# A second token tile of a selective scan's input: from scaled and transposed to a product with a diagonal of B

## The chip, the cores and the metric

One core of one Trainium2 chip runs the whole program. The metric is the device time of one execution in microseconds (us); the lower the better. The median of three runs of the kernel before is 910.09 us (909.96 to 910.84).

## The reference, cut to what matters

A layer of four parts on 16 sequences of 256 tokens, model width 128, each part on a layer-normed input and with a residual: causal attention, a routed feed-forward with 8 experts, a Mamba block with its own dense feed-forward, and the routed feed-forward once more. The change lies in the Mamba block's selective scan. With 256 inner channels d and N = 16 states n, for every token t:

```
delta     = softplus(dt @ w_dt + b_dt)                 # [t, d]
deltaA    = exp(delta[..., None] * A)                  # [t, d, n]
deltaBu   = delta[..., None] * Bc[:, :, None, :] * xm[..., None]
h         = deltaA[t] * h + deltaBu[t]                 # over the tokens of a sequence
y[t]      = (h * Cc[t][None, :]).sum(-1)
```

The input of the scan for state n is therefore du[t, d] * B[t, n], with du = delta * xm.

## The kernel before, in words

The stage of the scan works channel by channel: partitions are channels (two blocks b of 128), the free axis is tokens. The 4096 tokens are cut into NG = 8 groups of G = 512 tokens (two sequences), a group into GT = 4 tiles of 128 tokens. One **step** m = 16 g + n does state n of group g, for both blocks at once, so there are STEPS = 128 steps. The order of the work is written out by hand: each engine has a loop over m, and semaphores tie the loops together.

What one step takes, engine by engine:

- **ScalarE (ACT)**, in its loop at L826: `decayed(m)` makes deltaA by two exponentials of 128x510 (L809) into one of two `decay` buffers, waiting for scan m-2 to free it (`c_h`). Then `scaled(m+1)` (L784) scales the transposed du (`duT`, tokens on partitions) by B, one copy of 128x256 for each of the tiles k = 0, 1, 2, with B as a scale per partition (L792). It writes `dBuT[m % 2]`, which is `wfold` or `dBuT1`, after TensorE has done with step m-1 there (`c_dBu`), and raises `c_scaled`.
- **VectorE (DVE)**, at L1306: `scan(m)` (L1289) runs the recurrence over 128x1024 straight from PSUM (`decay_ps`) and the decay buffer. `scaled_last(m+2)` (L1279) then makes a diagonal matrix of B for the fourth tile, from the identity in PSUM, into `diagB`.
- **TensorE (PE)**, at L1720: `turned_dBu(m)` fills `decay_ps[m % 2]`. It transposes the scaled tiles 0, 1, 2 (two blocks each, so six transposing products, L1654). The fourth tile isn't scaled by ACT at all: its unscaled transposed du lies in `dBuT[g % 2][:, 3]`, and a true product with `diagB` scales and turns it in one (two products, L1659). It waits for `c_scaled`, `c_scaled_last` and, for the PSUM buffer, scan m-2. Then `summed(m-3)` (L1672) turns h * C of three steps before into banks 0 and 1, eight transposing products that accumulate over n.
- **GpSimd (POOL)**, at L608: h * C of each step, 128x1024 (L611); SyncE loads the row of C for it.

Once in a group some other work goes between the steps. `turned_du(g+1, k)` at n = 8, 10, 12, 14 turns du of the next group: two transposing products (L1638) and one copy on ACT (L774, or L772 for k = 3). `turned_y(g-1)` at n = 2 copies the finished sums of the group before out of banks 0 and 1 with two ACT copies of 128x512 (L781, L782); ACT waits for `c_y` of that group's last state, which PE raises in its own step n = 2. `y_of(g-1, b)` at n = 4 and 6 is a product with 512 columns (L1684) and four transposing ones (L1686) on PE, and `gated(g-1, b)` follows it on VectorE (L1296) behind the scans n = 4 and 6. Group 0 has no group before it, so seven groups have these.

On VectorE the order is scan(m), scaled_last(m+2), a gate if there is one, scan(m+1). TensorE takes its instructions in order: what stands behind a long `y_of` waits for it.

Of the kernel before, what the change touches and what calls it, by code (L numbers as in the profile page):

```python
# [5 lines left out]
P = 128  # L6
ALU = mybir.AluOpType
ACT = mybir.ActivationFunctionType
# [39 lines left out]
def hybrid_kernel(nc, x_in, qk, ov, ln1_g, ln1_b, w_in, w_conv, b_conv, w_xproj, w_dt, b_dt, A_log, Dp, w_out,  # L48
# [10 lines left out]
    NB = DI // P  # L59
    N = A_log.shape[1]  # L60
# [3 lines left out]
    G = 512  # L64
    NG = T // G
    GT = G // P
# [9 lines left out]
    with ExitStack() as ctx:  # L76
        def sb(name, shape, dt=F32):
            return ctx.enter_context(nc.sbuf_tensor(name, shape, dt))

        def sem(name):  # L80
            return ctx.enter_context(nc.semaphore(name))

        bank = [ctx.enter_context(nc.psum_tensor(f"bank{k}", [P, 512], F32)) for k in range(4)]
        decay_ps = ctx.enter_context(nc.psum_tensor("decay_ps", [P, 2, NB, G], F32))
# [105 lines left out]
        ident = sb("ident", [P, P])  # L190
# [49 lines left out]
        dBuT = [wfold, dBuT1]  # L240
        duT = sb("duT", [P, 2, GT - 1, DI])
        C_bc2 = sb("C_bc2", [P, 2, G])
        C_bc = [C_bc2[:, 0], C_bc2[:, 1], win_s[:, :]]
        B_T = sb("B_T", [P, NT, N])
# [112 lines left out]
        c_dBu = sem("c_dBu")  # L357
# [266 lines left out]
        def _(act):  # L624
            ch = Chain(act, a_chain)
            A = nc.scalar.activation
# [139 lines left out]
            def turned_du(g, k):  # L766

                act.wait_ge(c_uT_ps, g * GT + (k + 1))
                if k == GT - 1:
                    if g > 1:  # L770
                        act.wait_ge(c_dBu, (g - 1) * N)
                    A(dBuT[g % 2][:, k, :], bank[3][:, 0:DI], ACT.Copy).then_inc(c_uT, 1)  # L772
                else:
                    A(duT[:, g % 2, k], bank[3][:, 0:DI], ACT.Copy).then_inc(c_uT, 1)  # L774

            def turned_y(g):
# [7 lines left out]
            def scaled(m):  # L784

                g, n = m // N, m % N
                if m > 1:
                    act.wait_ge(c_dBu, m - 1)
                if n == 0:
                    act.wait_ge(c_uT, g * GT + GT - 1)  # L790
                for k in range(GT - 1):
                    last = A(dBuT[m % 2][:, k, :], duT[:, g % 2, k], ACT.Copy, scale=B_T[:, g * GT + k, n:n + 1])  # L792
                last.then_inc(c_scaled, 1)

# [17 lines left out]
            for g in range(1, NG):  # L812
                folded(g)
                softened(g)
                if g >= NG - GT:
                    if g < NG - 1:
                        turned_du(0, g - (NG - GT))
                if g == NG - 2:
                    act.wait_ge(m_bt, 1)
                    scaled(0)  # L820
                    act.wait_ge(m_delta, NG - 1)
                    act.wait_ge(c_zero, 1)
                    decayed(0)
            turned_du(0, GT - 1)
            act.wait_ge(m_bt, NG)
            for m in range(STEPS):  # L826
                g, n = m // N, m % N
                if m > 0:
                    decayed(m)
                if m + 1 < STEPS:  # L830
                    scaled(m + 1)
                if g + 1 < NG and n in DU_TURNS:
                    turned_du(g + 1, DU_TURNS.index(n))
                if g > 0 and n == Y_LAG:
                    turned_y(g - 1)
# [545 lines left out]
        def _(pe_):  # L1381
            mm, tr = nc.tensor.matmul, nc.tensor.transpose
# [174 lines left out]
            for k in range(TAPS):  # L1557
                last = mm(bank[6][:, k * P:(k + 1) * P], ones_row[0:1, :], wconv_row[0:1, k, 0:P], start=True,
                          stop=True)
# [82 lines left out]
            def turned_dBu(m):  # L1642

                pe_.wait_ge(c_scaled, m + 1)
                pe_.wait_ge(c_scaled_last, m + 1)
                if m > 1:
                    pe_.wait_ge(c_h, m - 1)
                else:
                    pe_.wait_ge(m_raw, NG + 1 + m)
                    pe_.wait_ge(m_relu, NG - 1 + m)  # L1650
                g = m // N
                for k in range(GT - 1):
                    for b in range(NB):
                        tr(decay_ps[:, m % 2, b, k * P:(k + 1) * P], dBuT[m % 2][:, k, b * P:(b + 1) * P],  # L1654
                           ident[:, :])
                if m % N == 0:
                    pe_.wait_ge(c_uT, (g + 1) * GT)
                for b in range(NB):
                    last = mm(decay_ps[:, m % 2, b, G - P:G], dBuT[g % 2][:, GT - 1, b * P:(b + 1) * P],  # L1659
                              diagB[:, m % 2], start=True, stop=True)  # L1660
                last.then_inc(c_dBu, 1)
# [58 lines left out]
            for m in range(STEPS + SUM_LAG):  # L1720
                g, n = m // N, m % N
                if m < STEPS:
                    turned_dBu(m)
                if g + 1 < NG and n in DU_TURNS:
                    turned_du(g + 1, DU_TURNS.index(n))
                if m >= SUM_LAG:
                    summed(m - SUM_LAG)
                if 0 < g < NG and n in Y_TURNS:
                    y_of(g - 1, Y_TURNS.index(n))
                if m == STEPS or m == STEPS + 1:  # L1730
                    out_proj(m - STEPS)
# [103 lines left out]
```

## Time and profile before

| | |
|---|---|
| median of three runs | 910.09 us |
| the profiled execution's own time | 910.72 us |
| its span, first to last instruction | 908.7 us |
| VectorE busy over the span | 683.0 us (75%) |
| TensorE busy over the span | 666.0 us (73%), mean granted clock 0.877 |
| ScalarE busy over the span | 555.3 us (61%) |
| GpSimd busy over the span | 457.8 us (50%) |

The scan's 128 steps take the stretch from 318.77 us (start of the first scan) to about 642 us. A timeline row gives the start, the length (from the first start to the last end where xN instructions of one kind are merged), the engine, the line, the operation with what it writes and reads, and in brackets how long the engine was idle before and who released it. Since consecutive instructions of one engine overlap a little, the true cost of one in a stream is the distance between two starts, not the length.

### The profile page before, as it was taken

What the parts mean: (1) busy time and instruction counts of PE and PEld (TensorE: products, weight loads), DVE (VectorE), ACT (ScalarE), POOL (GpSimd) and SP (SyncE); (2) the same over time, 40 slices, a digit from 0 to 9 for tenths busy, and PEclk for the clock granted to TensorE, in tenths of its full rate; (3) what the DMA queues carried; (4) which work ended last, traced back from release to release, by engine and by line L of the source; (5) the groups of instructions that cost most, each with busy time, mean ns of one, the idle gap of its engine ahead of it and who ended that gap; (6) DMA issues with size and microseconds to landing.
All of it is one profiled execution on the core that took longest, in us unless ns stands there. A gap on an engine that the chain in (4) does not pass through costs nothing.

```text
span 908.7 us, 14486 instructions
## 1 busy us (share of the span) xinstructions
PE 666.0 (73%) x4541; PEld 538.5 (59%) x4542; DVE 683.0 (75%) x1727; ACT 555.3 (61%) x1180; POOL 457.8 (50%) x314
## 2 busy tenths in 40 slices
PE   3997016964999788989898999989899960169600
PEld 2886006862443378878787888878677750068500
DVE  7885882547946699999999999999987668835322
ACT  1565311333768999999999999999455544113200
POOL 4000006737400099899999989898410000067374
PEclk9999556996999899999999999999999985569955
DMA  8000301432100223333333333233400003024333
GB/s 227 13 1 1 93 0 47 110 75 53 35 2 6 40 81 105 101 110 96 109 99 104 106 104 106 95 112 120 128 1 1 1 1 93 0 49 111 73 99 81
DMA packets 61926, 63.37 MB, mean 70 GB/s; under 512 B 9095, under 2 KB 42698, under 8 KB 61866
## 3 DMA queue, kind: packets, MB, share of 16 engines
q1 hardware_dynamic: 57322, 53.30, 19.8%
q0 software_dynamic: 4544, 9.32, 4.7%
q8 instruction: 32, 0.52, 0.2%
q14 instruction: 28, 0.23, 0.1%
HBM read 50.92 MB, written 11.67 MB: 69 GB/s over the span
## 4 chain that ended last, share of the span: by engine, by line
ACT 35%; PE 26%; DVE 16%; POOL 12%; issue 7%; DMA 3%; DVEq 0%; POOLq 0%; SPq 0%; ACTq 0%
ACT work L809 16%; ACT dBuT L792 8%; ACT wfold L792 8%; POOL work L585 7%; POOL r_zs L590 5%; DVE work L1022 4%; PE bank L1756 3%; PE bank L1589 2%; PE bank L1580 2%; PE decay_ps L1618 1%; DMA work<-normed_rows,source 1%; PE decay_ps L1601 1%; PE bank L1744 1%; PE decay_ps L1744 1%; PE decay_ps L1702 1%
## 5 line engine op out<-in xcount | busy, mean ns | idle before, releaser
L1289 DVE TENSOR_TENSOR_SCAN work<-work,decay_ps 128x1024 f32<-128x1024 f32 x128 | 291.2, 2276 | 7.0 <-issue 3.2
L611 POOL TENSOR_TENSOR work<-work,C_bc 128x1024 f32<-128x1024 f32 x86 | 204.0, 2375 | 14.6 <-DVE work L1289 10.8
L585 POOL DMA_INDIRECT work<-normed_rows,source x78 | 74.9, 961 | 270.0 <-DVE source L1123 246.7
L809 ACT ACTIVATE work<-r_delta,Aneg 128x510 f32<-128x510 f32 x256 | 170.8, 721 | 1.6 <-DVE work L1272 1.0
L1672 PE MATMUL bank<-ident,work 128*128 128x128 f32 x1024 | 132.7, 273 | 0.0
L1672 PEld LDWEIGHTS bank<-ident,work 128*128 128x128 f32 x1024 | 115.9, 142 | 0.2 <-POOL work L611 0.2
L611 POOL TENSOR_TENSOR work<-work,win_s 128x1024 f32<-128x1024 f32 x42 | 99.7, 2375 | 7.1 <-DVE work L1289 5.1
L695 ACT ACTIVATE work<-bank 128x256 f32<-128x256 f32 x78 | 30.0, 384 | 91.5 <-PE bank L1528 88.5
L792 ACT ACTIVATE dBuT<-duT,B_T 128x256 f32<-128x256 f32 x192 | 83.6, 508 | 0.0
L792 ACT ACTIVATE wfold<-duT,B_T 128x256 f32<-128x256 f32 x192 | 83.5, 507 | 0.1
L590 POOL DMA_INDIRECT r_zs<-routed_out,pos x64 | 60.7, 949 | 41.6 <-DMA routed_out<-work 22.7
L1654 PE MATMUL decay_ps<-ident,wfold 128*128 128x128 f32 x384 | 55.5, 281 | 24.1 <-ACT wfold L792 19.8
L1654 PEld LDWEIGHTS decay_ps<-ident,wfold 128*128 128x128 f32 x384 | 42.0, 142 | 35.7 <-ACT wfold L792 34.9
L1654 PE MATMUL decay_ps<-ident,dBuT 128*128 128x128 f32 x384 | 55.2, 280 | 6.2 <-ACT dBuT L792 3.2
L1654 PEld LDWEIGHTS decay_ps<-ident,dBuT 128*128 128x128 f32 x384 | 42.0, 142 | 16.5 <-ACT dBuT L792 16.0
L1163 DVE SCALAR_TENSOR_TENSOR X<-r_zs,gate,X 128x128 f32<-128x128 f32 x64 | 18.3, 346 | 42.1 <-DMA r_zs<-routed_out,pos 41.7
L1539 PE MATMUL decay_ps<-r_du,work 128*128 x312 | 43.9, 293 | 5.6 <-ACT work L695 4.7
L1489 PE MATMUL bank<-n_reached,same_expert 128*128 128x3 bf16 x30 | 5.6, 187 | 54.8 <-DVE work L1022 54.8
L1539 PEld LDWEIGHTS decay_ps<-r_du,work 128*128 128x128 f32 x312 | 39.4, 201 | 10.3 <-issue 10.2
L1528 PE MATMUL bank<-work 128*128 128x128 f32 x312 | 42.9, 290 | 2.6 <-DVE work L1143 2.6
L689 ACT ACTIVATE r_zs<-r_zs,rows_p 128x1248 bf16<-128x1248 bf16 x2 | 2.7, 1336 | 67.4 <-DVE r_zs L1112 67.4
L1141 DVE COPY work<-r_du 128x256 f32 x78 | 20.5, 310 | 28.8 <-PE bank L1528 25.9
(280 smaller groups left out, 1417.3 us busy)
## 6 DMA issues: line engine op xcount, KB each, us to landing
C_bc<-routed_out SPq DMA_DIRECT2D x86, 256.0 KB, 3.1
win_s<-routed_out SPq DMA_DIRECT2D x42, 256.0 KB, 3.2
routed_out<-work SPq DMA_DIRECT2D x26, 192.0 KB
normed_rows<-r_zs SPq DMA_DIRECT2D x2, 2048.0 KB, 9.0
X<-in_L_attn_a_input_data SPq DMA_DIRECT2D x4, 512.0 KB, 5.9
r_du<-in_L_ffn_W SPq DMA_DIRECT2D x2, 1024.0 KB, 7.3
r_du<-in_L_ffn_W SPq DMA_DIRECT2D x4, 512.0 KB, 9.1
out<-X SPq DMA_DIRECT2D x8, 256.0 KB, 2.3
```

The lines of the kernel that those rows point to most:

```text
L585: pool.indirect_dma_start(out=xin[:, i % 2, s, :], out_offset=None, in_=normed_rows, in_offset=bass.IndirectOffsetOnAxis(ap=source[:, k:k ...
L590: pool.indirect_dma_start(out=Y[:, j, :], out_offset=None, in_=routed_out, in_offset=bass.IndirectOffsetOnAxis(ap=pos[:, j:j + 1], axis=0) ...
L611: pool.tensor_tensor(h[:, m % 4], h[:, m % 4], col(C_bc[m % 3]).broadcast_to([P, NB, G]), ALU.mult).then_inc(c_hC, 1)
L695: A(rhT[:, s], bank[s][:, 0:F], ACT.Gelu).then_inc(f.h, 1)
L792: last = A(dBuT[m % 2][:, k, :], duT[:, g % 2, k], ACT.Copy, scale=B_T[:, g * GT + k, n:n + 1])
L809: last = A(o, d, ACT.Exp, scale=Aneg[:, b, n:n + 1])
L1022: last = V.tensor_scalar(reached[:, c], probT, cand[:, c:c + 1].bitcast(F32), 0.0, ALU.is_ge, ALU.add, accum_out=n_reached[:, c:c + 1])
L1289: V.tensor_tensor_scan(h[:, m % 4].rearrange("p b t -> p (b t)"), decay[:, m % 2].rearrange("p b t -> p (b t)"), decay_ps[:, m % 2].rearra ...
L1528: last = mm(bank[s][:, c * P:(c + 1) * P], W1x[:, s, c * P:(c + 1) * P], rxT[:, s], start=True, stop=True)
L1539: last = mm(bank[7][:, s * P:(s + 1) * P], rhT[:, s, c * P:(c + 1) * P], W2s[:, bass.ds(who[s], 1), c, :].rearrange("p a d -> p (a d)"), s ...
L1654: tr(decay_ps[:, m % 2, b, k * P:(k + 1) * P], dBuT[m % 2][:, k, b * P:(b + 1) * P], ident[:, :])
L1672: last = mm(bank[k // 2][:, at:at + P], h[:, m % 4, b, k * P:(k + 1) * P], ident[:, :], start=(n == 0 and at == 0), stop=(n == N - 1), is_ ...
```

## The change

ACT no longer scales tile 2 (GT - 2) of each step. It makes a diagonal of B for it instead: a copy of the 128x128 identity, scaled by B per partition, into the first 128 columns of `dBuT[m % 2][:, 2]`. TensorE replaces the two transposing products of that tile by two true products of the unscaled `duT[:, g % 2, 2]` with that diagonal. TensorE now reads tile 2 of `duT` itself, so ACT's copy that refills it (two groups later) first waits until TensorE has done with it. The wait for `c_uT` in the first step of a group now stands in front of four products and not of two.

```diff
             def turned_du(g, k):
...
                 else:
+                    if k == GT - 2 and g > 1:
+                        act.wait_ge(c_dBu, (g - 1) * N)
                     A(duT[:, g % 2, k], bank[3][:, 0:DI], ACT.Copy).then_inc(c_uT, 1)
...
             def scaled(m):
...
-                for k in range(GT - 1):
+                A(dBuT[m % 2][:, GT - 2, 0:P], ident[:, :], ACT.Copy, scale=B_T[:, g * GT + GT - 2, n:n + 1])
+                for k in range(GT - 2):
                     last = A(dBuT[m % 2][:, k, :], duT[:, g % 2, k], ACT.Copy, scale=B_T[:, g * GT + k, n:n + 1])
                 last.then_inc(c_scaled, 1)
...
             def turned_dBu(m):
...
-                for k in range(GT - 1):
+                for k in range(GT - 2):
                     for b in range(NB):
                         tr(decay_ps[:, m % 2, b, k * P:(k + 1) * P], dBuT[m % 2][:, k, b * P:(b + 1) * P],
                            ident[:, :])
                 if m % N == 0:
                     pe_.wait_ge(c_uT, (g + 1) * GT)
+                for b in range(NB):
+                    mm(decay_ps[:, m % 2, b, G - 2 * P:G - P], duT[:, g % 2, GT - 2, b * P:(b + 1) * P],
+                       dBuT[m % 2][:, GT - 2, 0:P], start=True, stop=True)
                 for b in range(NB):
                     last = mm(decay_ps[:, m % 2, b, G - P:G], dBuT[g % 2][:, GT - 1, b * P:(b + 1) * P],
                               diagB[:, m % 2], start=True, stop=True)
```

## Rows read from the trace of the kernel before

**Rows 1.** Page, part 4: engines' shares of the chain that ended last.
```profile
ACT 35%; PE 26%; DVE 16%; POOL 12%; issue 7%; DMA 3%; DVEq 0%; POOLq 0%; SPq 0%; ACTq 0%
```

**Rows 2.** Windows, one group: us, PE, PEld, DVE, ACT, POOL busy, PEclk, DMA, GB/s.
```profile
420.40:461.40 41.00, 37.44 (x311) 33.79 (x310) 40.44 (x35) 40.98 (x88) 37.97 (x16) 1.00 0.35 104
```

**Rows 3.** Timeline of VectorE, steps 0 to 7 of group 3.
```profile
439.98 2.27 DVE L1289 TENSOR_TENSOR_SCAN work<-work,decay_ps 128x1024 f32<-128x1024 f32 x1
442.18 0.32 DVE L1279 TENSOR_SCALAR resets<-bank,B_T 128x128 f32<-128x128 f32 x1
442.42 2.27 DVE L1289 TENSOR_TENSOR_SCAN work<-work,decay_ps 128x1024 f32<-128x1024 f32 x1
...
447.79 2.29 DVE L1289 TENSOR_TENSOR_SCAN work<-work,decay_ps 128x1024 f32<-128x1024 f32 x1 [0.42 <-issue]
...
453.58 2.29 DVE L1289 TENSOR_TENSOR_SCAN work<-work,decay_ps 128x1024 f32<-128x1024 f32 x1
...
458.47 0.68 DVE L1296 TENSOR_TENSOR r_xm<-bank,r_zs 128x512 f32<-128x512 f32 x1
459.06 2.27 DVE L1289 TENSOR_TENSOR_SCAN work<-work,decay_ps 128x1024 f32<-128x1024 f32 x1
```

**Rows 4.** Timeline of ScalarE, a turn of du, then steps 2 to 4 of group 3.
```profile
425.24 0.36 ACT L774 ACTIVATE duT<-bank 128x256 f32<-128x256 f32 x1
425.51 1.32 ACT L809 ACTIVATE work<-r_delta,Aneg 128x510 f32<-128x510 f32 x2
...
444.20 1.32 ACT L792 ACTIVATE dBuT<-duT,B_T 128x256 f32<-128x256 f32 x3
445.40 0.60 ACT L781 ACTIVATE wff<-bank 128x512 f32<-128x512 f32 x1
...
446.35 1.35 ACT L809 ACTIVATE work<-r_delta,Aneg 128x510 f32<-128x510 f32 x2
447.58 1.32 ACT L792 ACTIVATE wfold<-duT,B_T 128x256 f32<-128x256 f32 x3
```

**Rows 5.** Timeline of TensorE, steps 4, 5 and 8 of group 3.
```profile
448.95 0.88 PE L1654 MATMUL decay_ps<-ident,wfold 128*128 128x128 f32 x6 [1.19 <-ACT wfold L792]
449.66 0.61 PE L1659 MATMUL decay_ps<-resets,dBuT 128*128 128x128 f32 x4
450.11 1.04 PE L1672 MATMUL bank<-ident,work 128*128 128x128 f32 x8
450.98 1.02 PE L1684 MATMUL bank<-r_xm,diagD 128*128 128x512 f32 x2
...
452.28 0.82 PE L1654 MATMUL decay_ps<-ident,dBuT 128*128 128x128 f32 x6
452.93 0.61 PE L1659 MATMUL decay_ps<-resets,dBuT 128*128 128x128 f32 x4
...
460.60 0.38 PE L1638 MATMUL bank<-ident,r_du 128*128 128x128 f32 x2
460.82 1.04 PE L1672 MATMUL bank<-ident,work 128*128 128x128 f32 x8
```

**Rows 6.** Chain of waits in order of time: start us, us, what (dense stage).
```profile
658.60 1.66 ACT work L847 x4
```

**Rows 7.** Timeline of TensorE and VectorE, first steps of group 0.
```profile
317.34 1.22 PE L1659 MATMUL decay_ps<-resets,wfold 128*128 128x128 f32 x4
...
318.77 2.29 DVE L1289 TENSOR_TENSOR_SCAN work<-work,decay_ps 128x1024 f32<-128x1024 f32 x1 [2.86 <-PE decay_ps L1659]
...
319.87 1.01 PE L1659 MATMUL decay_ps<-resets,wfold 128*128 128x128 f32 x4
```

**Rows 8.** Timeline of VectorE: scans 0 and 7 of group 1.
```profile
357.75 2.27 DVE L1289 TENSOR_TENSOR_SCAN work<-work,decay_ps 128x1024 f32<-128x1024 f32 x1
...
377.06 2.27 DVE L1289 TENSOR_TENSOR_SCAN work<-work,decay_ps 128x1024 f32<-128x1024 f32 x1
```

## The prediction

> **What bounds the kernel now.** I start with the page's chain that ended last. ScalarE leads it [rows 1], but that is a share over stages with different limits, so the next view is the table by stage. One group of 16 scan steps lasts 41.00 us, and in it ScalarE is busy 40.98 us, VectorE 40.44 and TensorE 37.44, at a granted clock of 1.00 [rows 2]. The five groups from 379 to 584 us repeat this row to a few hundredths. The reader is to see that ScalarE is the bound, and that VectorE follows by half a microsecond: what ScalarE gives up cannot all come back.
>
> The timelines give what one step costs as distances between starts.
>
> - VectorE: scan to scan 442.42 - 439.98 = 2.44 (2.436 over many steps); a gate puts 459.06 - 458.47 = 0.59 between [rows 3].
> - ScalarE: two exponentials 447.58 - 446.35 = 1.23, three copies 445.40 - 444.20 = 1.20, so 2.43; the copies of y add 446.35 - 445.40 = 0.95, a turn of du 425.51 - 425.24 = 0.27 [rows 4].
> - TensorE: six transposing products 0.65 (0.71 just after a wait), two true ones 449.66 to 450.11 = 0.45, the eight of `summed` 450.11 to 450.98 = 0.87, together 1.97; `y_of` 450.98 to 452.28 = 1.30, a turn of du 0.22 [rows 5].
>
> So VectorE and ScalarE tie in a plain step. Per group ScalarE adds 0.95 + 4 x 0.27 = 2.03 and VectorE 2 x 0.59 = 1.18: VectorE alone would need 16 x 2.436 + 1.18 = 40.16, which is 0.84 below the measured 41.00.
>
> Where VectorE loses that 0.84 matters. Scan 3 starts after 0.42 of idle because ScalarE came late by the copies of y; scan 5, at 453.58, starts 0.65 after TensorE began its last two products at 452.93, whose four passes end at 453.54 [rows 3, 5]. **TensorE is already late once in a group**, in the stretch behind the first `y_of`, although it has 3.5 us of idle time per group.
>
> **The change part by part.** *ScalarE.* One copy of 128x256 becomes one of 128x128. Streamed, an exponential of 510 columns costs 1.23 / 2 = 0.615 and a copy of 256 costs 1.20 / 3 = 0.40 [rows 4]; that is 0.00085 per column, so 128 fewer save 0.108. A streamed 128x128 activation with a scale per partition isn't in the trace. Its nearest row is four with a scale and a bias per partition, 1.66 / 4 = 0.41 [rows 6], as much as the copy of 256. So the saving lies between 0 and 0.2 (half the copy); I take 0.108, since it comes from the same form of instruction with the same single pointer. A step is then 2.32, a group 16 x 2.32 + 2.03 = 39.2: ScalarE falls below VectorE.
>
> *TensorE.* Two transposing products (0.65 / 6 = 0.108 each) become two true ones. The form is that of L1659: 0.225 each [rows 5]. The step grows by 2 x 0.117 = 0.23 to 2.20, still below VectorE's 2.436; the group holds 16 x 2.20 + 2.60 + 0.88 = 38.7 us of it. The bounds of a product: as little as a transposing one (0.108), or half the whole length of the merged pair, 0.61 / 2 = 0.31. I take 0.225, the nearest row by form.
>
> The Trainium skill speaks against this step ("TensorE: Matmul & The Clock Gate", section Terms): the transposing mode is said to be four times as fast as an ordinary product for fp32. By it the new pair would cost four times the old one; the measured ratio here is 0.225 / 0.108 = 2.1.
>
> *The path through the y stretch*, in us from the start of scan 0 of a group, with the new step. The diagonal of step 2 stands ready at 442.18 + 0.32 - 439.98 = 2.52, TensorE starts at 2.57 (0.05 to wake, as ScalarE's end at 448.90 to 448.95 shows [rows 3 to 5]). Four transposing products after a wait 0.71 - 0.22 = 0.49, four true ones 0.90, `summed` 0.87 and 0.22 until ScalarE sees it: 5.05. Copies of y 0.95, exponentials 1.23, then copies to TensorE's start 448.95 - 447.58 - 0.108 = 1.26: TensorE starts step 4 at 8.49, where before it stood at 448.95 - 439.98 = 8.97. That is all ScalarE's gain. From here TensorE doesn't rest: step 4 takes 0.49 + 0.90 + 0.87 and `y_of` 1.30 (12.05), step 5 0.43 + 0.90 + 0.87 (14.25), step 6 with the second `y_of` 3.50 (17.75), then four transposing products 0.43 and 1.10 from the first of four true products to the scan (0.65 for two [rows 3, 5] and 0.45 more): **scan 7 starts at 19.28**. Before it was 459.06 - 439.98 = 19.08 [rows 3]. The nine steps to the next group go at VectorE's 2.436 in both. So a group lasts 0.20 longer, not 0.84 shorter: what ScalarE frees, TensorE spends.
>
> Of the seven groups with a y stretch, group 1 took 377.06 - 357.75 = 19.31 [rows 8], so it stays; six pay 0.20: **+1.2 us**.
>
> *The start.* In step 0 the wait for `c_uT` now holds four products. The first two begin at 317.34 and the scan at 318.77 follows them [rows 7]. There the four passes take 1.01, against 0.61 later: 0.10 more each, so about 0.21 for one. Four more passes put off the first scan, and with VectorE full in group 0 all after it: **+0.85 us**. In later groups that turn of du was made at n = 14 and costs nothing.
>
> *The added wait* of ScalarE at n = 12 asks for products that ended some 12 steps earlier: nothing. Were TensorE that far behind, the next exponentials would queue behind it and VectorE wait for them. The diagonal itself has no wait of its own beyond the old copy's, GpSimd's product stays under a step (37.97 of 41.00 [rows 2]), and no DMA, no queue of SyncE or GpSimd is touched.
>
> **Sum.** +1.2 + 0.85 = +2.05 us; the profiled execution's 910.72 would be 912.8. It stands 0.63 above the median; on the median of 910.09 I give 912.1. About 0.2%, 1.8 us, is what a measurement of this kernel can tell from no change, so this lies just beyond it.
>
> **The rivals.**
>
> *Faster: TensorE stays covered and VectorE becomes the bound.* Then a group lasts 40.16: 7 x 0.84 = 5.9 gained, less 0.85: 905.0. For it: ScalarE is busy 40.98 of 41.00, and scan 3's 0.42 goes with it [rows 2, 3]. Against: scan 7 must start by 18.24, so the path with its 20 true products must shorten by 1.04, a product cost 0.17 and not 0.225. Chance 0.14.
>
> *No change to be told.* The same path with passes a hair quicker (0.107 rather than 0.1125; there are 40 on it) gives back the 0.20; the start alone stays: 910.9. The path differs from before by the difference of large sums, so this is near. Chance 0.34, with 908.3 to 911.9.
>
> *Slower by more.* The small copy costs as much as the large one [rows 6], so that the change doesn't do what it says and ScalarE isn't relieved: the copies of y, at 445.40 - 439.98 = 5.42 before [rows 3, 4], then wait 0.23 longer for TensorE's longer step 2, TensorE starts step 4 at 9.2, scan 7 at 20.0: 0.9 x 7 + 0.85 = 7.2, 917.3. Or a product costs 0.25 among others: 0.5 more a group, 915.6. Chance 0.05 each.
>
> *Bound by TensorE.* If a true product costs four transposing ones (0.43), a step takes 0.43 + 0.45 + 0.87 + 0.87 = 2.62, beyond VectorE's; a group 16 x 2.62 + 3.48 = 45.4, group 0 42.8 against 39.0: 7 x 4.4 + 3.8 = 34.6, 944.7. Chance 0.02. This is what the rule of the Trainium skill cited above would make of the time.
>
> **How the numbers follow.** The forecast has 0.40 (its own range 911.9 to 914.0). Slower by over 0.2%: 0.40 + 0.10 + 0.02 = 0.52; within: 0.34; faster: 0.14. The range 908.0 to 916.0 holds the forecast, the case of no change and the dearer product; it leaves out the faster case and the two dearest, about 0.2.
>
> **What would show it.** ScalarE's busy time in a group falls to about 39 and gets idle time; three copies take 1.09. TensorE's four true products stand 0.90 long in each step, with no idle time from step 4 to step 8 of a group; scans 5 and 7 wait for it; scan 0 to scan 7 takes 19.3, a group 41.2; the first scan starts 0.85 later after its release. Wrong it would be if groups came at 40.2 with TensorE idle before each step, or if the small copy showed a distance of 0.40.

## The result, and the profile after

The changed kernel takes 911.23 us (median of 13 runs, 910.88 to 913.05), the kernel before 910.09 (13 runs). The ratio over all these runs is 1.0021, with a 95% interval of 1.0013 to 1.0029: **slower by 0.2%**, about 1.9 us (1.2 to 2.6). The medians are only 1.14 us apart: of the changed kernel's runs eight lie between 910.88 and 911.60 and five between 912.46 and 913.05, so its median falls into the lower part. The effect is a small one; the stage of the scan, below, shows it more sharply than the total. The profiled execution's span went from 908.7 to 910.9 us. Line numbers after are a little higher: the scan is L1292, the exponentials L812, the diagonal L793, the two scaled copies L795, the transposing products L1657, the new true products L1662, those of the fourth tile L1665, `summed` L1678, `y_of` L1690 and L1692.

The page's chain that ended last, of the changed kernel:

```profile
PE 46%; ACT 16%; DVE 16%; POOL 12%; issue 7%; DMA 2%; DVEq 0%; POOLq 0%; SPq 0%; ACTq 0%
```

Against [rows 1], TensorE and ScalarE have changed places. The table by stage of the changed kernel, one group (columns as in [rows 2]):

```profile
441.29:482.50 41.21, 40.02 (x343) 37.55 (x341) 40.54 (x35) 39.50 (x87) 37.96 (x16) 1.00 0.34 103
```

A group takes 41.21 us and not 41.00. ScalarE got 1.5 us freer (39.50 busy), TensorE 2.6 us fuller (40.02). VectorE, which is what has to be fed, does the same work in a slightly longer time.

The timelines of the changed kernel show where. VectorE, scans 0, 3, 5 and 7 of one group:

```profile
482.60 2.28 DVE L1292 TENSOR_TENSOR_SCAN work<-work,decay_ps 128x1024 f32<-128x1024 f32 x1
...
490.04 2.29 DVE L1292 TENSOR_TENSOR_SCAN work<-work,decay_ps 128x1024 f32<-128x1024 f32 x1
...
496.17 2.29 DVE L1292 TENSOR_TENSOR_SCAN work<-work,decay_ps 128x1024 f32<-128x1024 f32 x1 [0.37 <-PE decay_ps L1665]
...
501.88 2.29 DVE L1292 TENSOR_TENSOR_SCAN work<-work,decay_ps 128x1024 f32<-128x1024 f32 x1
```

Scan 3 comes 7.44 after scan 0 and not 7.81 as in [rows 3]: the wait for ScalarE behind the copies of y is nearly gone. Scan 5 now names TensorE's last products as its releaser, and scan 7 comes 19.28 after scan 0, where it came 19.08 after before. Of the 0.37 won up to scan 3, scans 4 and 5 give back 0.34, and scan 7 comes 0.20 later than before.

ScalarE and TensorE in the same group, steps 2 to 5, and the starts of TensorE's steps 6 and 7:

```profile
487.65 0.60 ACT L783 ACTIVATE wff<-bank 128x512 f32<-128x512 f32 x1 [0.24 <-PE bank L1678]
...
489.84 0.40 ACT L793 ACTIVATE wfold<-ident,B_T 128x128 f32<-128x128 f32 x1
490.13 0.90 ACT L795 ACTIVATE wfold<-duT,B_T 128x256 f32<-128x256 f32 x2
490.93 1.32 ACT L812 ACTIVATE work<-r_delta,Aneg 128x510 f32<-128x510 f32 x2
491.08 0.66 PE L1657 MATMUL decay_ps<-ident,wfold 128*128 128x128 f32 x4 [1.04 <-ACT wfold L795]
491.58 0.61 PE L1662 MATMUL decay_ps<-wfold,duT 128*128 128x128 f32 x4
492.02 0.61 PE L1665 MATMUL decay_ps<-resets,wfold 128*128 128x128 f32 x4
492.47 1.04 PE L1678 MATMUL bank<-ident,work 128*128 128x128 f32 x8
493.34 1.02 PE L1690 MATMUL bank<-r_xm,diagD 128*128 128x512 f32 x2
...
494.64 0.60 PE L1657 MATMUL decay_ps<-ident,dBuT 128*128 128x128 f32 x4
...
496.84 0.60 PE L1657 MATMUL decay_ps<-ident,wfold 128*128 128x128 f32 x4
...
500.34 0.60 PE L1657 MATMUL decay_ps<-ident,dBuT 128*128 128x128 f32 x4
```

The small copy costs 490.13 - 489.84 = 0.29 in the stream, the three copies 490.93 - 489.84 = 1.09 against 1.20 in [rows 4]. The copies of y now wait 0.24 for TensorE, where ScalarE had no idle time before. TensorE starts step 4 at 8.48 after scan 0 (8.97 before) and then runs on without a gap up to step 8: four true products in 0.89, a step with `y_of` in 494.64 - 491.08 = 3.56.

The start of the scan, changed kernel (to compare with [rows 7]):

```profile
317.29 0.36 ACT L772 ACTIVATE wfold<-bank 128x256 f32<-128x256 f32 x1
317.70 1.22 PE L1662 MATMUL decay_ps<-wfold,duT 128*128 128x128 f32 x4 [0.51 <-ACT wfold L772]
318.72 1.06 PE L1665 MATMUL decay_ps<-resets,wfold 128*128 128x128 f32 x4
319.57 1.06 PE L1657 MATMUL decay_ps<-ident,dBuT 128*128 128x128 f32 x4
319.98 2.29 DVE L1292 TENSOR_TENSOR_SCAN work<-work,decay_ps 128x1024 f32<-128x1024 f32 x1 [3.72 <-ACT work L812]
```

From the first product behind the wait to the first scan it is 319.98 - 317.70 = 2.28 us; before it was 318.77 - 317.34 = 1.43. The row names ScalarE as the scan's releaser, but in the code its exponentials for this step stand ahead of the copy at 317.29, and those that end just ahead of the scan are the next step's; the scan's own last input is TensorE's L1665, which ends at 319.78.

What comes ahead of the scan varies by up to 2.9 us over the eight profiled executions of this document. So the following compares the stage alone: from TensorE's transposition of the identity, which stands just ahead of the scan's first step, to the start of scan 126, the last scan whose start a row gives (the row merges it with scan 127; in the kernel before the two end at 640.11 + 4.45 = 644.56, a little behind the 642 given as the stage's end). Before, then changed:

```profile
314.71 0.47 PE L1719 MATMUL bank<-ident 128*128 128x128 f32 x1 [4.76 <-DVE B_T L1250]
...
640.11 4.45 DVE L1289 TENSOR_TENSOR_SCAN work<-work,decay_ps 128x1024 f32<-128x1024 f32 x2
```

```profile
315.07 0.47 PE L1725 MATMUL bank<-ident 128*128 128x128 f32 x1 [4.75 <-DVE B_T L1253]
...
642.57 4.46 DVE L1292 TENSOR_TENSOR_SCAN work<-work,decay_ps 128x1024 f32<-128x1024 f32 x2
```

| kernel | stage, us | group 0 | group 1 | groups 2 to 6 |
|---|---|---|---|---|
| before | 314.71 to 640.11: 325.40 | 38.98 | 41.23 | 41.00 |
| changed | 315.07 to 642.57: 327.50 | 38.98 | 41.22 | 41.20 to 41.21 |

The stage is 2.10 us longer. Of it 0.85 is the start, and six groups at about 0.21 make 1.26: groups 2 to 6, and group 7, of which the stage holds the y stretch.

### The profile page after: what moved, and what is told of

Read it like the earlier page. It is cut to its first block, busy times and chain, and to the rows that moved or that the text cites. A ratio compares the mean times of both kernels' runs of the same rounds, so it can differ in the third digit from the quotient of the medians.

```text
span 910.9 us, 15004 instructions
## 1 busy us (share of the span) xinstructions
PE 684.8 (75%) x4797; PEld 565.7 (62%) x4798; DVE 684.6 (75%) x1727; ACT 544.5 (60%) x1180; POOL 458.3 (50%) x314
## 4 chain that ended last, share of the span: by engine, by line
PE 46%; ACT 16%; DVE 16%; POOL 12%; issue 7%; DMA 2%; DVEq 0%; POOLq 0%; SPq 0%; ACTq 0%
POOL work L585 8%; ACT work L812 7%; PE bank L1678 7%; POOL r_zs L590 5%; PE decay_ps L1657 4%; DVE work L1025 4%; PE decay_ps L1665 4%; PE decay_ps L1662 4%; PE bank L1762 3%; PE bank L1592 2%; ACT wfold L795 2%; PE bank L1583 2%; ACT dBuT L795 1%; PE decay_ps L1621 1%; PE bank L1690 1%
## 5 line engine op out<-in xcount | busy, mean ns | idle before, releaser
L1292 DVE TENSOR_TENSOR_SCAN work<-work,decay_ps 128x1024 f32<-128x1024 f32 x128 | 291.7, 2280 | 8.4 <-ACT work L812 3.7
L812 ACT ACTIVATE work<-r_delta,Aneg 128x510 f32<-128x510 f32 x256 | 170.0, 715 | 7.1 <-DVE work L1292 5.7
L1678 PE MATMUL bank<-ident,work 128*128 128x128 f32 x1024 | 132.5, 273 | 0.0
L1678 PEld LDWEIGHTS bank<-ident,work 128*128 128x128 f32 x1024 | 116.1, 141 | 0.0
L795 ACT ACTIVATE dBuT<-duT,B_T 128x256 f32<-128x256 f32 x128 | 57.6, 501 | 0.0
L795 ACT ACTIVATE wfold<-duT,B_T 128x256 f32<-128x256 f32 x128 | 57.6, 500 | 0.0
L1657 PE MATMUL decay_ps<-ident,wfold 128*128 128x128 f32 x256 | 40.8, 282 | 9.6 <-ACT wfold L795 7.3
L1531 PEld LDWEIGHTS bank<-work 128*128 128x128 f32 x312 | 39.3, 202 | 4.7 <-DVE work L1146 3.9
L1282 DVE TENSOR_SCALAR resets<-bank,B_T 128x128 f32<-128x128 f32 x128 | 41.8, 327 | 0.6 <-PE bank L1725 0.6
L1657 PE MATMUL decay_ps<-ident,dBuT 128*128 128x128 f32 x256 | 39.6, 278 | 1.5 <-DVE resets L1282 0.9
```

The lines of the kernel that those rows point to most:

```text
L812: last = A(o, d, ACT.Exp, scale=Aneg[:, b, n:n + 1])
L1282: V.tensor_scalar(diagB[:, m % 2], bank[2][:, 0:P], B_T[:, g * GT + GT - 1, n:n + 1], None, ALU.mult).then_inc(c_scaled_last, 1)
L1292: V.tensor_tensor_scan(h[:, m % 4].rearrange("p b t -> p (b t)"), decay[:, m % 2].rearrange("p b t -> p (b t)"), decay_ps[:, m % 2].rearra ...
L1531: last = mm(bank[s][:, c * P:(c + 1) * P], W1x[:, s, c * P:(c + 1) * P], rxT[:, s], start=True, stop=True)
L1678: last = mm(bank[k // 2][:, at:at + P], h[:, m % 4, b, k * P:(k + 1) * P], ident[:, :], start=(n == 0 and at == 0), stop=(n == N - 1), is_ ...
```

## The experiments

The theory (A in the expectations) is the prediction's: ScalarE's relief would bring 0.7 to 0.8 us a group, but TensorE's longer step stretches the uninterrupted path from step 4 to step 7, and the new place of a wait puts off the start. Its rivals are named with each run. Each ratio is to the kernel before, run beside the experiment: its medians are 909.09 us for the first four and 909.64 us for the last two, so the times in us aren't to be set against 910.09 or 911.23 directly.

**ScalarE's part alone.** The kernel before, with the diagonal in place of the third copy; TensorE turns both blocks of tile 2 from it, so the values of tile 2 are left out.

```diff
-                for k in range(GT - 1):
+                A(dBuT[m % 2][:, GT - 2, 0:P], ident[:, :], ACT.Copy, scale=B_T[:, g * GT + GT - 2, n:n + 1])
+                for k in range(GT - 2):
...
-                        tr(decay_ps[:, m % 2, b, k * P:(k + 1) * P], dBuT[m % 2][:, k, b * P:(b + 1) * P],
+                        tr(decay_ps[:, m % 2, b, k * P:(k + 1) * P], dBuT[m % 2][:, k, (b if k < GT - 2 else 0) * P:(b + 1 if k < GT - 2 else 1) * P],
```

> The kernel before with ScalarE's part of the change alone: the third copy is the 128x128 diagonal, while TensorE keeps its six transposing products (both blocks of tile 2 are turned from that diagonal, so the values of tile 2 are left out). Theory A (TensorE's longer step spends what ScalarE frees): with a short TensorE step VectorE becomes the bound, a group of 16 steps lasts 40.2 to 40.3 us instead of 41.00, the first scan is not delayed, so about 5.5 us less than before: 904.6. Rival B (VectorE ties with ScalarE, so relief of ScalarE is worth nothing): groups stay at 41.0, 910.

Measured: 904.82 us (4 runs), ratio to before 0.9953 (0.9938 to 0.9968). One group:

```profile
436.69:476.98 40.29, 37.21 (x309) 33.80 (x308) 40.26 (x35) 39.85 (x88) 38.01 (x16) 1.00 0.35 106
```

VectorE is busy 40.26 of 40.29: it is the bound, as theory A has it, and ScalarE's relief alone is worth 0.71 us a group. The stage takes 313.19 to 633.38, 5.2 us less than before. Rival B falls: the tie was in the single step, not in the group.

**TensorE's part alone.** The changed kernel, but ScalarE writes the diagonal twice, so that its third copy has 256 columns as before.

```diff
-                A(dBuT[m % 2][:, GT - 2, 0:P], ident[:, :], ACT.Copy, scale=B_T[:, g * GT + GT - 2, n:n + 1])
+                A(dBuT[m % 2][:, GT - 2, :].rearrange("p (r c) -> p r c", r=2), col(ident[:, :]).broadcast_to([P, 2, P]),
+                  ACT.Copy, scale=B_T[:, g * GT + GT - 2, n:n + 1])
```

> The changed kernel with TensorE's part alone: ScalarE writes the diagonal twice, 128x256 as before, so that its copies cost what they did; the result is the same. Theory A: ScalarE is not relieved and waits longer for TensorE's step 2, and TensorE's path through the y stretch is longer; a group lasts 41.9 to 42.3 us, seven groups and the start together 7 to 9 us more than before: 917 to 919. Rival B (TensorE has 3.5 us of idle time per group, so its four longer products are hidden): groups at 41.0, only the start's 0.85 us is lost, 911.

Measured: 918.32 us (4 runs), ratio to before 1.0111 (1.0090 to 1.0131). One group, with its scans 0 and 7:

```profile
441.94:484.19 42.25, 40.29 (x342) 37.48 (x341) 40.66 (x34) 41.13 (x88) 37.92 (x17) 1.00 0.34 100
```

```profile
442.04 2.29 DVE L1293 TENSOR_TENSOR_SCAN work<-work,decay_ps 128x1024 f32<-128x1024 f32 x1
...
462.10 2.29 DVE L1293 TENSOR_TENSOR_SCAN work<-work,decay_ps 128x1024 f32<-128x1024 f32 x1
```

and, of who waited for whom in this group (us in total, times, longest):

```profile
ACT duT L776 <- PE bank L1642: 0.8, 1, 0.8
```

The products alone cost 1.25 us a group, although TensorE had 3.56 us of idle time in one before and is busy only 2.85 longer. Rival B of this run falls: idle time in a group doesn't cover work that falls into the full stretch. ScalarE, unrelieved, is busy 41.13 and now also waits 0.84 for TensorE at a turn of du and 0.19 for scan 5: 42.16 of 42.25, so it sets the pace. The changed kernel has that wait at the turn of du too (0.94), but there ScalarE has 1.71 us of idle time. Scan 7 stands 20.06 after scan 0. The two parts apart make -0.71 and +1.25 a group, together they make +0.21: they aren't independent, since ScalarE's relief starts TensorE's path earlier: step 4 begins 451.30 - 442.04 = 9.26 after scan 0 here and 8.48 in the changed kernel.

**The wait of step 0 split.**

```diff
                 if m % N == 0:
-                    pe_.wait_ge(c_uT, (g + 1) * GT)
+                    pe_.wait_ge(c_uT, g * GT + GT - 1)
                 for b in range(NB):
                     mm(decay_ps[:, m % 2, b, G - 2 * P:G - P], duT[:, g % 2, GT - 2, b * P:(b + 1) * P],
                        dBuT[m % 2][:, GT - 2, 0:P], start=True, stop=True)
+                if m % N == 0:
+                    pe_.wait_ge(c_uT, (g + 1) * GT)
```

> The changed kernel with the wait for the turned du split: the products of tile 2 wait for tile 2's turn alone, those of tile 3 for tile 3's. Theory A: in step 0 the two new products run before the wait, the first scan starts 0.85 us earlier after its release and all later scans with it, groups stay at 41.2: 0.85 us less than the changed kernel, 910.4. Rival C (a later start is absorbed, because ScalarE runs ahead meanwhile): the first scan is earlier but the seven groups give it back, 911.2.

Measured: 910.97 us, ratio to before 1.0021 (1.0012 to 1.0030). The start in its timeline:

```profile
316.40 1.06 PE L1662 MATMUL decay_ps<-wfold,duT 128*128 128x128 f32 x4
316.70 0.36 ACT L772 ACTIVATE wfold<-bank 128x256 f32<-128x256 f32 x1
317.26 1.08 PE L1667 MATMUL decay_ps<-resets,wfold 128*128 128x128 f32 x4
318.54 2.29 DVE L1292 TENSOR_TENSOR_SCAN work<-work,decay_ps 128x1024 f32<-128x1024 f32 x1 [2.86 <-PE decay_ps L1667]
```

The new products now run while ScalarE still copies the fourth tile's du. From the identity's transposition (314.49) to the first scan it is 4.05 us; it was 4.06 before and 4.91 in the changed kernel. The groups stay at 41.20 to 41.22, and the stage takes 314.49 to 641.14: 326.65, which is 0.85 less than the changed kernel's. So in the stage nothing is absorbed, against rival C. In the total time the run is inconclusive: its ratio is that of the changed kernel, and its interval, 1.6 us wide, is wider than the effect.

**The y products and gates one step earlier.**

```diff
-        Y_TURNS = (4, 6)
-        GATES = (4, 6)
+        Y_TURNS = (3, 5)
+        GATES = (3, 5)
```

> The changed kernel with the two y products and the two gates one step earlier each (n = 3 and 5 in place of 4 and 6): the first y product then lies in TensorE's idle time in which it waits for ScalarE after the copies of y. Theory A (the loss is the uninterrupted path of TensorE from step 4 to step 7): TensorE catches up before scan 5 and scan 7, a group lasts 40.2 to 40.4 us, 5.5 to 7 us less than the changed kernel: 904.2 to 905.7. Rival D (TensorE, busy 40.0 of 41.2 us in a group, is short of time as a whole): groups stay at 41.0 to 41.2, 910 to 911.

Measured: 904.68 us (5 runs, 904.49 to 904.84), ratio to before 0.9948 (0.9935 to 0.9962). The first constant also lets SyncE load the weights of the second feed-forward one step earlier in the last group, outside the groups compared. One group, and TensorE at its steps 3 and 4:

```profile
437.43:477.73 40.30, 40.06 (x343) 37.48 (x341) 40.25 (x35) 39.41 (x88) 37.95 (x16) 1.00 0.36 105
```

```profile
443.94 1.04 PE L1678 MATMUL bank<-ident,work 128*128 128x128 f32 x8
...
444.82 1.02 PE L1690 MATMUL bank<-r_xm,diagD 128*128 128x512 f32 x2
...
446.12 0.60 PE L1657 MATMUL decay_ps<-ident,wfold 128*128 128x128 f32 x4
```

The first y product now fills the time in which TensorE stood idle (1.04 us ahead of step 4 in the changed kernel). TensorE does the same work, 40.06 us by this view, in 40.30 instead of 41.21, and VectorE is full again. That settles rival D: it wasn't TensorE's total that cost the time but where its work lay. The gates moved along with the y products, and what each is worth alone wasn't measured. The stage takes 313.01 to 634.21, 6.3 us less than the changed kernel's.

**The same placement without the change.** The kernel before, with the same two lines.

> The kernel before with the y products and gates at n = 3 and 5. Theory A: before the change ScalarE's own work (40.98 of 41.00 us per group) sets the pace, so an earlier y product helps little: groups at 40.8 to 41.0, 0 to 1.5 us less than before, 908.6 to 910.1. Rival D: the placement is worth the same with or without the change, groups at 40.2 to 40.4, 904 to 905.

Measured: 910.59 us, ratio to before 1.0004 (0.9993 to 1.0016). One group:

```profile
439.47:480.39 40.92, 37.97 (x310) 33.77 (x309) 40.27 (x35) 40.90 (x87) 37.95 (x16) 1.00 0.37 103
```

ScalarE is busy 40.90 of 40.92; moving TensorE's work can't help while ScalarE sets the pace. The placement is worth 0.91 us a group with the change and 0.08 without it. Group 0, which has no y product, took 39.27 in this execution in place of 38.98: TensorE's granted clock stood at 0.53 to 0.55 from 323.5 to 327.2 us, where the other seven profiled executions show 1.00, and scans 3 and 4 came 0.29 late. That loss is not the placement's.

**Placement and split wait together.**

> The changed kernel with the y products and gates at n = 3 and 5 and with the wait of step 0 split. Theory A: both gains add, groups at 40.2 to 40.4 and the first scan 0.85 us earlier: 6.5 to 8 us less than the changed kernel, 903.3 to 904.8, which is faster than both kernels. Rival C: the start is absorbed, 904.2 to 905.7 as with the y products alone.

Measured: 904.74 us, ratio to before 0.9940 (0.9921 to 0.9959). One group:

```profile
439.52:479.84 40.32, 40.07 (x343) 37.48 (x341) 40.27 (x35) 39.43 (x88) 37.99 (x16) 1.00 0.37 106
```

The stage takes 315.93 to 636.33: 320.40, which is 7.1 less than the changed kernel's, the sum of 6.3 and 0.85 but for 0.05. In the total time it can't be told from the placement alone. Either version is faster than the kernel before by 0.5 to 0.6%, and by its ratio faster than the changed one by 0.7 to 0.8%.

## Why the prediction was right

It gave 912.1 us on 910.09, so +2.05, slower by just over 0.2%. The stage of the scan grew by 2.10 and the total by 0.21% (0.13 to 0.29), which is 1.9 us. The median alone would not have told the forecast from the rival of no change: 911.23 lies just below the forecast's own range of 911.9 to 914.0, inside the rival's of 908.3 to 911.9. What tells them apart is the mechanism: that rival keeps groups at 41.00 and the start's 0.85 alone, and the trace shows 41.21. Step by step:

- **ScalarE's saving**, taken as 0.108 a step: 1.20 - 1.09 = 0.11. The upper bound, a copy as dear as that of 256 columns [rows 6], fell: the neighbour with a scale and a bias per partition was the poorer guide (0.41 against the 0.29 measured), the slope between two forms with a scale alone the better.
- **TensorE's step**, taken as two products at 0.225: the four of the new step take 0.89, the form of L1659 told it [rows 5]. The rule of the Trainium skill ("TensorE: Matmul & The Clock Gate", section Terms), that the transposing mode is four times as fast for fp32, would have put a group at 45.4. The trace doesn't agree, with 41.21 and a ratio of 0.225 to 0.108, which is 2.1.
- **The path through the y stretch**: copies of y at 5.05 (487.65 - 482.60; predicted 5.05; the 0.22 in it behind `summed`, for which the prediction names no row, came out at 487.65 - 486.57 - 0.87 = 0.21), TensorE's steps 4 to 7 at 8.48, 12.04, 14.24 and 17.74 (8.49, 12.05, 14.25, 17.75), scan 7 at 19.28 (19.28), a group 41.21 (41.20). So the agreement isn't errors that cancel. The nine steps after it run at VectorE's pace, as assumed.
- **Group 1** was said to stay: 41.23 before, 41.22 after.
- **The start**: +0.85 predicted, 2.28 - 1.43 = 0.85 measured, and undone by the split wait. The price of 0.21 for a pass was read off a row of that stretch, without a reason. The profile shows one: TensorE's granted clock is 0.50 (1.2 GHz) there up to 321 us and 1.00 (2.4 GHz) from 322, after TensorE had stood idle for 4.75 us ahead of 315.07. The four passes of L1665 take 319.57 - 318.72 = 0.85 at the lower level and 0.45 in the groups.
- **The rivals.** VectorE as the bound at about 40.2 was real, but a different kernel was needed: it appears where TensorE's step is short (the small copy alone) or its y product lies elsewhere (the placement). The unrelieved ScalarE, priced at +7.2 with scan 7 at 20.0, came out at 20.06 when it was built, but its stage (313.50 to 648.15) is 9.25 longer than before. It was priced too cheaply in what follows scan 7: 42.25 - 20.06 = 22.19 us to the next group in place of 21.92. There ScalarE's wait of 0.84 at a turn of du lies, which the prediction hadn't priced and which is the likely cause. Group 0 grew by 0.16 too, and that has no such wait; its cause is open.

Not foreseen is a remainder: where VectorE is the bound a group takes 40.29 to 40.32, not the 40.16 worked out. In the kernel with the placement scan 3 still comes 444.97 - 442.40 = 2.57 after scan 2 instead of 2.44. That is most of it. ScalarE's exponentials behind the copies of y start at 443.55 there and end at 444.88, so these copies are the likely cause; no run took them away. With the small copy alone scan 3 loses nothing, and the loss lies at scan 5: it comes 449.68 - 446.54 = 3.14 after scan 4, where a scan and a gate take 3.03, and TensorE's last products end 0.03 ahead of it.

## What to carry to other kernels

Where two engines tie, price a swap between them along the one path that is already late, not by the idle time of a period: 3.56 us of idle time in 41 didn't cover 2.85 us more of products, because five of the sixteen steps lie on that path. A change that moves work from the bound to another engine often needs a second one, which moves other work of that engine into its idle time; here the second edit was worth nothing that could be told alone (1.0004) and turned +0.2% into -0.5% with the first. And a wait that comes to stand ahead of more work than it is for costs that work once, at the place where the wait is real.

## What the runs showed that was not expected

The chain that ended last misleads where engines tie. In the kernel with the earlier y products, of which this is the page's chain, VectorE is busy 40.25 of 40.30 us of a group:

```profile
PE 60%; DVE 16%; POOL 12%; issue 7%; DMA 2%; ACT 2%; DVEq 0%; POOLq 0%; SPq 0%; ACTq 0%
```

By it TensorE would lead with 60%. From 437 to 480 us that chain holds nothing but TensorE's own instructions and 0.7% of issue: where an engine hardly ever stands idle, and TensorE is busy 40.06 of the 40.30 too, the chain goes back from each instruction to the one before it on the same engine and never leaves it. The table by stage told more. In the kernel before it put ScalarE at 40.98 of 41.00, and two edits confirmed that: relief of ScalarE gained 0.71 us a group, an earlier y product on TensorE 0.08. For VectorE as the bound of the kernel with the earlier y products no edit did; there it rests on the busy time, and on its nine plain steps after scan 6 at 2.44 each.
